# First attention: the value products of a step split in two, high halves behind the scores and low halves at the end

### What is the reference?

```python
proj = x @ W_qkv
q, k, v = jnp.split(proj, (NQ * HD, (NQ + NKV) * HD), axis=-1)
...
attn = jnp.einsum('bqhmd,bkhd->bhmqk', q, k) * sm_scale
attn = jnp.where(mask, -jnp.inf, attn)
w = jax.nn.softmax(jnp.concatenate([attn, sink], axis=-1), axis=-1)[..., :-1]
out = jnp.einsum('bhmqk,bkhd->bqhmd', w, v).reshape(B, L, NQ * HD)
return out @ W_out
```

### Which lines change?

The value products of one step were issued together, behind the late turn: for each of two tiles the product of the high part and that of the low part, behind a wait for the low part. Now the two products of the high parts wait for ACT's casts alone and stand between the scores and the late turn, together with the waits for a free O and for v; the two products of the low parts stay behind the late turn. The number of instructions and the sizes stay as they are.

```diff
-            def values(g, b, st, before):
+            def values_high(g, b, st, before):
                 u = B * g + b
                 j = STEPS * u + st - 3
                 head, c = divmod(st - 3, 2)
+                par = b % 2 if st >= 3 else (b + 1) % 2
                 if c == 0:
                     if head == 0:
                         pe.wait_ge(v_done, u + 1)
                     if before or head > 0:
                         pe.wait_ge(o_add, GQ * u + head)
+                for i in range(2):
+                    pe.wait_ge(t_hi, 2 * j + 1 + i)
+                    nc.tensor.matmul(s.O[:], v[:, par, 2 * c + i, :], pT[0][:, i, :], start=c + i == 0, stop=False)
+
+            def values_low(g, b, st):
+                j = STEPS * (B * g + b) + st - 3
+                c = (st - 3) % 2
                 par = b % 2 if st >= 3 else (b + 1) % 2
                 for i in range(2):
                     pe.wait_ge(t_lo, 2 * j + 1 + i)
-                    for part in range(2):
-                        last = nc.tensor.matmul(s.O[:], v[:, par, 2 * c + i, :], pT[part][:, i, :],
-                                                start=c + i + part == 0, stop=c + i + part == 3)
+                    last = nc.tensor.matmul(s.O[:], v[:, par, 2 * c + i, :], pT[1][:, i, :],
+                                            start=False, stop=c + i == 2)
                 if c == 1:
                     last.then_inc(av_done, 1)
...
                     if this:
                         scores(g, b, st, before)
+                    if late:
+                        values_high(g, b, st, before)
                     late_turn(g, b, st, before, this)
                     if late:
-                        values(g, b, st, before)
+                        values_low(g, b, st)
```

### What did one profiled run look like?

One profiled execution on the slowest core, in us unless ns is written; L12 is line 12 of the kernel. 1 busy time (PEld: TensorE's weight loads), 2 busy tenths in 40 slices (PEclk: granted clock), 3 DMA queues, 4 the chain that ended last, 5 costly groups with the idle time before them and its releaser, 6 DMA issues. The chain is left out here.

```text
span 2935.5 us, 43354 instructions
## 1 busy us (share of the span) xinstructions
PE 2589.8 (88%) x12524; PEld 1963.6 (67%) x12524; DVE 2114.6 (72%) x3789; ACT 1614.1 (55%) x3757; POOL 1187.4 (40%) x1004
## 2 busy tenths in 40 slices
PE   4899989989899898999968899992999999699998
PEld 3676667667666676766746676772676776588886
DVE  2888888888888888888866776764776676345544
ACT  2676666766667666666643333221666676443331
POOL 2675665756666656666642100000000000154443
PEclk8999999999999999999989999996999999899999
DMA  3212212122222212222122111112000000110000
GB/s 106 63 48 55 62 52 57 49 59 55 55 55 55 59 48 59 55 52 65 45 91 81 50 49 41 46 47 104 1 1 1 0 1 1 38 49 15 14 1 29
DMA packets 91558, 133.02 MB, mean 45 GB/s; under 512 B 11712, under 2 KB 49088, under 8 KB 90432
## 3 DMA queue, kind: packets, MB, share of 16 engines
q1 hardware_dynamic: 91328, 130.29, 15.6%
HBM read 59.86 MB, written 19.01 MB: 27 GB/s over the span
## 5 line engine op out<-in xcount | busy, mean ns | idle before, releaser
L819 DVE TENSOR_TENSOR b_pT_lo<-T,b_pT_hi 128x512 fp32r<-128x512 f32 x512 | 329.2, 682 | 59.5 <-ACT b_pT_hi L692 57.4
L768 DVE TENSOR_REDUCE b_mx<-S 128x2 f32<-128x1024 f32 x256 | 311.8, 1218 | 75.8 <-PE S L436 75.8
L661 ACT ACTIVATE b_probs<-S,b_nm 128x512 f32<-128x512 f32 x512 | 350.6, 699 | 0.0
L450 PE MATMUL T<-ident,b_probs 128*128 128x128 f32 x2048 | 275.2, 279 | 34.8 <-ACT b_probs L661 19.1
L450 PEld LDWEIGHTS T<-ident,b_probs 128*128 128x128 f32 x2048 | 243.3, 143 | 81.8 <-issue 45.5
L692 ACT CAST b_pT_hi<-T 128x512 fp32r<-128x512 f32 x512 | 274.7, 587 | 36.7 <-PE T L450 30.7
L467 PE MATMUL O<-b_pT_hi,b_v 128*128 128x512 f32 x512 | 223.7, 437 | 27.7 <-DVE b_pT_lo L819 27.7
L502 POOL TENSOR_TENSOR b_rope_x<-b_rope_x,b_cos 128x512 f32<-128x512 f32 (+1 forms) x98 | 159.4, 1627 | 208.3 <-DVE b_rope_s L800 208.1
L467 PE MATMUL O<-b_pT_lo,b_v 128*128 128x512 f32 x512 | 204.9, 400 | 0.0
L1522 POOL TENSOR_TENSOR e_o_lo<-e_o,e_o_hi 128x512 fp32r<-128x512 f32 x16 | 20.4, 1278 | 417.6 <-ACT e_o_hi L1585 417.6
L436 PE MATMUL S<-b_kl,b_qs 128*128 128x512 f32 x512 | 182.8, 438 | 0.0
(11 more groups left out here) (238 smaller groups left out, 7442.4 us busy)
## 6 DMA issues: line engine op xcount, KB each, us to landing
b_qs<-b_rope_h SPq DMA_DIRECT2D x130, 128.0 KB, 2.3
b_qs<-b_rope_l SPq DMA_DIRECT2D x130, 128.0 KB, 2.3
d_q_raw<-in_w_ternary SPq DMA_DIRECT2D x96, 128.0 KB, 2.0
b_idx<-in_idx SPq DMA_DIRECT2D x33, 260.0 KB, 2.6
b_kh<-b_rope_h SPq DMA_DIRECT2D x66, 128.0 KB, 2.3
b_kl<-b_rope_l SPq DMA_DIRECT2D x66, 128.0 KB, 2.3
w<-b_wsel SPq DMA_DIRECT2D x32, 260.0 KB, 2.1
ffn_lo<-w SPq DMA_DIRECT2D x10, 768.0 KB, 4.2
```

The lines of the kernel that those rows point to most:

```text
L450: last = nc.tensor.transpose(s.T[:, i, P * t:P * (t + 1)], probs[:, head % 2, t, P * kt:P * (kt + 1)], s.ident[:])
L661: last = nc.scalar.activation(probs[:, h % 2, t, :], s.S[:, 2 * ((st - 1) % 2) + i, :], ACT.Exp, bias=nm[:, h % 2, t:t + 1], scale=SCALE, ...
L768: nc.vector.reduce_max(mx[:, st % 2, :], s.S[:, 2 * (st % 2):2 * (st % 2) + 2, :], AX.X).then_inc(mx_done, 1)
L819: nc.vector.tensor_tensor(pT[1][:, i, :], s.T[:, i, :], pT[0][:, i, :].bitcast(F32), ALU.subtract).then_inc(t_lo, 1)
```

### What were the times without the change?

| | |
|---|---|
| time, median of three | 2937.59 us (2936.3 to 2937.78) |
| time of the profiled execution | 2937.3 us |
| its span | 2935.5 us |
| PE, DVE, ACT, POOL busy over the span | 88%, 72%, 55%, 40% |
| PE, DVE, ACT, POOL busy from 800 to 1200 us | 365.91, 342.58, 274.69, 249.52 of 400 us |
| granted PE clock from 800 to 1200 us | 0.98 |
| value products (O<-b_pT_hi and O<-b_pT_lo) | 512 of each, 437 and 400 ns mean |
| b_pT_lo on DVE, b_pT_hi on ACT | 512 of each, 682 and 587 ns mean |

### What did the forecast say?

PE is mostly busy in the first attention, its remaining waits a ring through other engines. Per unit +0.46 (step 4), +0.46 (step 0), -0.46 (step 6), -0.2 us: about +0.25, times 32 +8 us, giving 2945 us, 2918 to 2966.

### Faster or slower?

Change in run time: +0.41%.

The changed kernel takes 2950.05 us (median of 5 executions, 2944.71 to 2961.77) where the kernel before takes 2937.59 us: a ratio of 1.0041, with a 95% interval from 1.0023 to 1.0058. It is slower by 12.5 us. The profiled execution took 2961.77 us, at the upper end of that spread, 24.5 us more than the profiled one of the kernel before (2937.3 us), so stretches of its trace are compared here, and not its span.

The account below looks back on a forecast made before the run.

Parts of the forecast that it names:

- a delay of two projections: Steps 0 and 4, where the late turn ends a projection: moved pair delays ACT's copy and DVE's shuffle, 0.46 us each.
- 0.25 us a unit: First attention, sum around one unit: about +0.25 us, times 32 units +8 us.
- the delay of step 4 passes through DVE: DVE runs nearly without a gap from step 4's shuffle to step 6's x, so 0.46 us returns there: +0.46 us.
- the delay of step 0 passes through the rotation: Copy, shuffle, POOL's rotation, ACT's split, casts and exponentials carry it to step 3's wait for probabilities: +0.46 us.
- the pair in step 6 gives 0.46 us back: Step 6: pair fills 0.46 of the 0.68 us wait for x; taken out behind the projection, -0.46 us.
- the gain of step 3 is mostly lost: Step 3's 0.46 us from the v wait is mostly lost: step 4's projection waits for DVE's normalisation.
- the 0.2 us that the forecast took back for ties and filled waits: Sum around a unit: 0.2 us taken back for ties and filled waits, leaving about +0.25 us.
- The way to a faster kernel that the forecast named: Projections' delays meet unseen slack, steps 3 and 6 keep 0.46 us each: 29 us less, 2909 us; faster had chance 0.29.

### Why was the prediction right, and where its sum was off?

**The outcome.** Forecast were 2945 us and, as the likelier side, slower; measured were 2950.05 us, 0.41% slower (0.23% to 0.58%). The direction was right, and so was the cause: a delay of two projections. The size was taken too small, 0.25 us a unit where a unit with the clock at full speed grew by 0.62 us (a unit is measured from one write of the low half of v to the next, since this write comes once a unit). That the total came out near is in part luck: such units would give 20 us and not the 8 that were forecast, and fewer drops of TensorE's clock, which the forecast didn't have, gave part of the difference back.

**The main cause.** In steps 0 and 4 of a unit the late turn is the second half of a query projection. The two products of the high parts, put between the scores and that half, delay its end by 0.46 us, and the end of a projection is what ACT, DVE and POOL wait for: ACT stood idle for it 1.69 us in step 4 of the kernel before, and 2.30 us after. With the old placement in these two steps alone, and the split kept in the six others, the kernel took 2917.53 us instead of 2950.05. With the split in step 0 alone it took 2966.69 us, 0.70% more than the kernel before (0.34% to 1.07%; its five executions fall into two groups, about 2952 and 2968 us). With the products in the new order, but all behind the late turn, it took 2938.14 us, 0.10% less with an interval that takes in no change, and a unit at full clock was as long as before, so the order and the separate waits don't carry the loss.

**That the delay of step 4 passes through DVE** was right, but PE meets it earlier than forecast. ACT's copy out of M and the output projection that waits for x lie 10.16 us apart in the kernel before, 10.17 us in the changed one and 10.16 us with steps 0 and 4 put back. The split in step 4 alone makes a unit in which the PE clock stays up 0.44 us longer. In that kernel PE's wait for x in step 6 stays at 0.68 us, and its wait for DVE's low parts in step 5 grows from 0.60 to 1.02 us; in the changed kernel a wait of 0.51 us for a free O stands in that place. As a time of the whole kernel this was not resolved: 2944.49 us, 0.09% more, with an interval from -0.12% to +0.29%.

**That the delay of step 0 passes through the rotation** was right as well: with the split in step 0 alone the shuffle, the rotation, ACT's split and the casts behind it all stand 0.42 us later, and the unit is 0.42 us longer. That it comes out at PE's wait for probabilities in step 3 was not: this wait is 0.60 us with and without the split in step 0. PE meets the delay before it, at the value products of step 2, which wait 0.39 us for a low part. In the changed kernel the waits for probabilities do grow, from 19.1 to 27.7 us in sum from 60 to 1500 us, but with steps 0 and 4 put back they are 26.9 us, so this is not the delay.

**That the pair in step 6 gives 0.46 us back** was half right. Alone it made a unit 0.22 us shorter, and the kernel 0.15% faster (0 to 0.30%). The pair does fill the wait for x, from 0.68 to 0.22 us, but in step 7 the spread transposes then wait 0.44 us for the next sum into x; only what DVE gains from earlier scores is kept. This is the term that was mis-sized: -0.46 us forecast, -0.22 us measured alone. With the split in all steps but 0 and 4, where a pair also stands ahead of those spread transposes, a unit is 0.3 us shorter.

**That the gain of step 3 is mostly lost** was right where the clock stays up: with the split in step 3 alone such a unit took 43.68 to 43.78 us, as before (43.75 and 43.77), and PE's wait for DVE's normalisation rose from 0.7 to 9.9 us from 60 to 1500 us, as forecast. The second mis-sized term is the 0.2 us that the forecast took back for ties and filled waits: in these units there is next to none. With the measured terms the sum is 0.44 + 0.42 - 0.22 + 0 = +0.64 us a unit, and the changed kernel has +0.62 us (44.38 against 43.76). Over 32 units that would be 20 us. That single terms add up so closely holds for this kind of unit, from the second sequence to the third.

**What the forecast didn't have**, and the likely reason why it was 12.5 us and not 20, is the clock of TensorE. In the kernel before PE idles 2.34 us for v in step 3 of some units, and in most of these the granted clock then falls to 0.50 of full speed, the level of 1.2 GHz, for 3.4 us. Three stretches about such a wait in the kernel before, then the same about the same unit of the changed kernel (busy us and instructions of PE, weight loads, DVE, ACT and POOL, then the granted clock, the DMA share and GB/s):

```profile
1020.00:1025.20 5.20, 2.86 (x20) 1.91 (x20) 5.10 (x8) 3.30 (x9) 5.05 (x5) 1.00 0.67 195
1025.20:1028.60 3.40, 3.40 (x14) 2.91 (x14) 3.29 (x5) 1.15 (x4) 3.24 (x3) 0.50 0.05 20
1028.60:1032.00 3.40, 3.40 (x19) 2.71 (x18) 1.87 (x4) 3.06 (x8) 1.71 (x2) 1.00 0.63 144
```

```profile
1033.00:1038.20 5.20, 3.59 (x22) 2.21 (x22) 5.10 (x8) 3.30 (x8) 5.05 (x5) 1.00 0.68 189
1038.20:1041.60 3.40, 2.95 (x19) 2.41 (x19) 3.29 (x5) 2.00 (x6) 3.31 (x3) 1.00 0.07 27
1041.60:1045.00 3.40, 3.40 (x18) 2.63 (x17) 2.67 (x4) 2.03 (x7) 2.05 (x2) 1.00 0.61 142
```

PE's own timeline in the kernel before shows what the drop costs, and in the changed kernel that the wait has been cut in two, 0.40 us for O and 1.21 us for v, with the pair between them:

```profile
1025.00 0.96 PE L341 MATMUL M<-ident,b_spread 128*128 128x128 f32 x4 [2.34 <-DVE b_v L807]
...
1026.19 0.63 PE L467 MATMUL O<-b_pT_lo,b_v 128*128 128x512 f32 x1
1026.62 0.63 PE L467 MATMUL O<-b_pT_hi,b_v 128*128 128x512 f32 x1
```

```profile
1036.10 0.73 PE L466 MATMUL O<-b_pT_hi,b_v 128*128 128x512 f32 x2 [0.40 <-DVE b_o L794]
1038.03 0.66 PE L341 MATMUL M<-ident,b_spread 128*128 128x128 f32 x4 [1.21 <-DVE b_v L816]
```

At half clock the products start 0.43 us apart instead of 0.23. The Trainium skill, TensorE: Matmul & The Clock Gate, section "Wait — 56ns, not 53.3ns?", gives 426.7 ns from start to start for a matmul of 512 columns at 1.2 GHz; the trace agrees there. In the changed kernel this kind of stretch without a drop is 44.38 us long and with one 45.26 us, so a drop costs some 0.9 us; in the kernel before it costs 1.0 to 1.3 us (44.77 to 45.03 against 43.76).

Between the first and the last write of v the profiled execution before has 16 stretches at half clock, the changed one 9, the one with step 3 alone 11. Sorted by sequence, the 12.9 us lie where hardly any drop falls in either kernel: the eight stretches from the first sequence to the second are 7.1 us longer, the eight from the third to the fourth 6.6 us. The two other kinds, in which nearly all drops fall, are 0.7 us shorter and as long as before. That step 3 alone left clean units unchanged and still made the kernel 0.21% faster (0.05% to 0.37%) supports the clock as what step 3 gives. But how many drops an execution has varies, only one execution of each kernel was traced, and the share of the drops in the 12.5 us was not measured by itself.

**The rivals.** PE's new wait for a free O, 21.2 us from 60 to 1500 us, looked like a second cause. It stands in place of the wait for DVE's low parts, 23.7 us in the kernel before, which the change removes. With steps 0 and 4 put back it fell to 4.5 us though every wait for a free O stood where the change has it: it came from the late DVE. The way to a faster kernel that the forecast named, steps 3 and 6 keeping 0.46 us each, didn't come about, but a part of it is real: without the two harmful steps the split made the kernel 1.0% faster than before (0.64% to 1.36%; 0.8% by the medians), with units at full clock 0.3 us shorter and 8 stretches at half clock instead of 16.

### What carries over to other kernels?

Ready work is not free filler for an in-order engine: what counts is what stands behind it. The Trainium skill, TensorE: Matmul & The Clock Gate, section "Step-by-step: what each phase is for", says that weight loads are pulled ahead but matmuls keep their program order, and the timeline here agrees (the projection's next product starts 0.47 us after the first of the pair, at the pair's own pace). So move work ahead of instructions whose wait ends late (here v in step 3, x in step 6), and keep it behind those whose result another engine already idles for (here the end of each projection); decide it step by step, not for the loop as a whole. A wait that has been filled is a gain only if the next wait for the same slow engine leaves some of it. And a delay has to be looked for at the first wait for the late engine, which can be a step or more ahead of the wait that one had in mind (here the value products of steps 5 and 2); a wait that grew is not yet the mark of the delay, unless it shrinks again when the delay is taken out.

### What was not expected of the hardware?

A single wait of 2.34 us, with PE busy before and after it, was followed by 3.4 us at half clock, and the same unit with the wait split by two matmuls was not. It isn't a rule for each unit: of the eight stretches of this kind the profiled executions had a drop in six before and in two after the change. Over all eight kernels, those with a pair in step 3 had a drop in 6 of 24, those without in 25 of 40 (from 3 to 7 of 8 in each), so the pair seems to make drops rarer, and this is a count over one execution of each. In these two kernels a drop cost 0.9 to 1.3 us of a unit of 44 us, twice as much as the 0.46 us of the pair, or more.
